# One key and value tile moved to split fp32r products, with a reordered start, in an early-fusion encoder layer on 8 cores

### What is the reference?

```python
h = jnp.tanh(x @ W1 + b1)                # token product, "hidden"
energy = h @ W2 + b2                     # "energies"
weights = softmax(energy, axis=1)        # over an axis of length 1; "logits", "weights"
x = x * weights
h = concatenate([x, txt_embedding])
n = layernorm(h)                         # "image_statistics", "scales", "scaled"
q, k, v = n @ Wq.T + bq, n @ Wk.T + bk, n @ Wv.T + bv      # "project"
k_phi = (exp(k @ orf.T / dk**.25 - |k|^2 / (2 sqrt(dk))) + eps) / sqrt(m)    # "score", "exp_k"
kv, ksum = einsum(k_phi, v), k_phi.sum(rows)                # "sums"
out = (q_phi @ kv) / (q_phi @ ksum) @ Wo.T + bo
h = h + out; h = h + low_rank_ffn(layernorm(h))
```

### What was edited?

- Tile 3 joins the tiles that multiply in fp32r parts. Only tile 3's half of chunk 1 is split: ScalarE makes the high part after the second tanh, VectorE the low part after the eviction of tile 1.
- The high part of the weights is made by ScalarE in two halves ahead of the first tanh instead of one piece after it. The low part is made by GpSimd in two halves, behind the text ids and ahead of the first `rstd`, instead of by VectorE before tile 4.
- The columns of chunk 0 are loaded ahead of the token weights.
- TensorE warms up on 7 blocks instead of 9, projects tile 0 ahead of the first token product, puts the energies of chunks 0 and 1 between the two halves of tiles 1 and 2, and makes the third token product between the transposes of tiles 0 and 1.
- VectorE makes the second logits between the evictions of tiles 0 and 1.

```diff
--- before.py
+++ after.py
@@ -38,7 +38,8 @@
 NORM_EPS = 1e-5
 
 
-SPLIT_FROM = 2
+SPLIT_FROM = 1
+FIRST_SPLIT = 3
 CHUNK_TILES = [[0, 1], [2, 3], [4, 5], [6, 7]]
 CHUNKS = len(CHUNK_TILES)
 OWN = 2
@@ -301,6 +302,9 @@
         def slot(g):
             return RING if g == TXT_TILE else g % RING
 
+        def split_cols(c):
+            return slice(tile_cols(max(FIRST_SPLIT, CHUNK_TILES[c][0])).start, CHUNK)
+
         def xT_chunk(c):
             return xT[:, KD * CHUNK * c:KD * CHUNK * (c + 1)]
 
@@ -330,8 +334,8 @@
                 sp.dma_start(xh[:, chunk_cols(c), :], xrow[:, chunk_cols(c), :]).then_inc(x_in[c], 16)
 
             sp.dma_start(kvw[:], kv_w).then_inc(kv_in, 16)
+            load_cols(0)
             sp.dma_start(tokw[:], tok_w).then_inc(tok_in, 16)
-            load_cols(0)
             load_rows(0)
             load_cols(1)
             load_rows(1)
@@ -423,7 +427,14 @@
                     pool.wait_ge(hbx_ready, t + 1)
                     nc.gpsimd.tensor_tensor(hb[0:r, t, :], hbx[0:r, t, :], bor[0:r, :], ALU.add).then_inc(hb_ready, 1)
 
+            def weights_lo(k):
+
+                pool.wait_ge(w_hi_ready, k + 1)
+                nc.gpsimd.tensor_tensor(wkv_parts[:, 1, k, :], wkv[:, k, :], wkv_parts[:, 0, k, :].bitcast(F32), ALU.subtract).then_inc(w_lo_ready, 1)
+
             text_ids()
+            weights_lo(0)
+            weights_lo(1)
             rstd(0)
             rstd(1)
             gather_txt()
@@ -511,9 +522,9 @@
                 act.wait_ge(scores_done, TURN_OF["q", hh] + 1)
                 nc.scalar.activation(qphi[:, hh * PPH:(hh + 1) * PPH, 0:N2], ps[:, S_BANK:S_BANK + PPH, 0:N2], ACT.Exp).then_inc(phi_ready, 1)
 
-            def weights_hi():
-                act.wait_ge(centred, KD)
-                nc.scalar.activation(wkv_parts[:, 0], wkv[:], ACT.Copy).then_inc(w_hi_ready, 1)
+            def weights_hi(k):
+                act.wait_ge(centred, k + 1)
+                nc.scalar.activation(wkv_parts[:, 0, k, :], wkv[:, k, :], ACT.Copy).then_inc(w_hi_ready, 1)
 
             def query_weights_hi():
                 act.wait_ge(centred, 2 * KD)
@@ -521,16 +532,19 @@
 
             def x_hi(c):
                 act.wait_ge(xT_in[c], 16)
-                nc.scalar.activation(x_parts[:, c - SPLIT_FROM, 0], halves(xT_chunk(c)), ACT.Copy).then_inc(x_hi_ready, 1)
+                cols = split_cols(c)
+                nc.scalar.activation(x_parts[:, c - SPLIT_FROM, 0, :, cols], halves(xT_chunk(c))[:, :, cols], ACT.Copy).then_inc(x_hi_ready, 1)
 
             spread_bias()
             act.wait_ge(tok_in, 16)
+            weights_hi(0)
+            weights_hi(1)
             hidden(0)
-            weights_hi()
             exp_logits(0)
             act.wait_ge(orf_in, 16)
             nc.scalar.activation(orf[:], orf_raw, ACT.Copy, scale=float(DK) ** -0.25).then_inc(orf_ready, 1)
             hidden(1)
+            x_hi(1)
             exp_logits(1)
             hidden(2)
             evacuate(0)
@@ -688,10 +702,6 @@
                                                              op0=ALU.mult, op1=ALU.add)
                 ins.then_inc(proj_ready, 1)
 
-            def weights_lo():
-                dve.wait_ge(w_hi_ready, 1)
-                nc.vector.tensor_tensor(wkv_parts[:, 1], wkv[:], wkv_parts[:, 0].bitcast(F32), ALU.subtract).then_inc(w_lo_ready, 1)
-
             def place_keys3():
                 dve.wait_ge(turned, T_OF[3] + 1)
                 dve.wait_ge(scores_done, TURN_OF["k", CHUNK_TILES[1][-1]] + 1)
@@ -704,8 +714,9 @@
 
             def x_lo(c):
                 dve.wait_ge(x_hi_ready, c - SPLIT_FROM + 1)
-                nc.vector.tensor_tensor(x_parts[:, c - SPLIT_FROM, 1], halves(xT_chunk(c)), x_parts[:, c - SPLIT_FROM, 0].bitcast(F32),
-                                        ALU.subtract).then_inc(x_lo_ready, 1)
+                cols = split_cols(c)
+                nc.vector.tensor_tensor(x_parts[:, c - SPLIT_FROM, 1, :, cols], halves(xT_chunk(c))[:, :, cols],
+                                        x_parts[:, c - SPLIT_FROM, 0, :, cols].bitcast(F32), ALU.subtract).then_inc(x_lo_ready, 1)
 
             def query_eps(hh):
                 dve.wait_ge(phi_ready, TURN_OF["q", hh] + 1)
@@ -722,15 +733,15 @@
             image_statistics(1)
             scaled(0)
             project(("kv", 0))
+            logits(1)
             project(("kv", 1))
-            logits(1)
+            x_lo(1)
             weights(1)
             scales(1)
             scaled(1)
             project(("kv", 2))
             project(("kv", 3))
             image_statistics(2)
-            weights_lo()
             x_lo(2)
             logits(2)
             weights(2)
@@ -905,15 +916,18 @@
                 else:
                     pe.wait_ge(proj_ready, READY_OF[before])
 
-            def project(g):
+            def project(g, between=None):
                 e, c = ("kv", g), CHUNK_OF[g]
                 bank_free(e)
-                if c >= SPLIT_FROM:
-                    pe.wait_ge(w_lo_ready, 1)
+                if g >= FIRST_SPLIT:
+                    pe.wait_ge(w_lo_ready, KD)
                     pe.wait_ge(x_lo_ready, c - SPLIT_FROM + 1)
                     project_parts(ps[:, rotation_bank(e), 0:2 * D], g, wkv_parts)
                     return
+                pe.wait_ge(xT_in[c], 16)
                 for k in range(KD):
+                    if k == 1 and between is not None:
+                        energies(between)
                     pe.wait_ge(centred, k + 1)
                     ins = nc.tensor.matmul(ps[:, rotation_bank(e), 0:2 * D], halves(xT_chunk(c))[:, k, tile_cols(g)], wkv[:, k, :],
                                            start=k == 0, stop=k == KD - 1)
@@ -1072,21 +1086,19 @@
                     ins.then_inc(ksum_done, 1)
 
             pe.wait_ge(ones_set, 1)
-            keep_busy(9 * P)
+            keep_busy(7 * P)
             pe.wait_ge(warm_set, 1)
             spread_bias()
             mean_of(wkv_sum, wkv_added, ps[:, MEAN_BANK, 0:2 * D]).then_inc(mean_done, 1)
+            project(0)
             hidden(0)
-            project(0)
-            energies(0)
-            project(1)
+            project(1, between=0)
             hidden(1)
-            project(2)
-            energies(1)
+            project(2, between=1)
             pe.wait_ge(idn_in, 16)
             turn(0)
+            hidden(2)
             turn(1)
-            hidden(2)
             project(3)
             score(0)
             turn(2)
```

### What did one profiled run look like?

How to read it: one execution, slowest core, us unless ns; L and a number is a source line. 1 busy time by engine, 2 the same in 40 slices (tenths; PEclk the granted TensorE clock), 3 DMA queues, 4 the chain that set the end, 5 groups by cost and what they waited for, 6 DMA issues and landing times.

```text
span 72.0 us, 1842 instructions; the slowest of 8 cores (70.3 to 72.0 us)
## 1 busy us (share of the span) xinstructions
PE 64.9 (90%) x746; PEld 45.6 (63%) x746; DVE 38.1 (53%) x116; ACT 30.2 (42%) x57; POOL 30.3 (42%) x44
## 2 busy tenths in 40 slices
PE   4998499999999999998999999999989899799740
PEld 4992446667578887774879767774554588675410
DVE  2030654997599779872993234520178868300260
ACT  0433072204754836068317175445524506279000
POOL 7100140300820051099999999999800004940000
PEclk9999999999999999999999999999999999999999
DMA  0986998999963000000000000000000000000022
GB/s 9 302 153 69 335 256 169 369 425 407 276 182 55 0 0 0 9 0 0 0 9 0 0 0 9 0 5 0 9 0 0 0 0 0 9 0 0 0 78 72
DMA packets 2810, 5.77 MB, mean 80 GB/s; under 512 B 457, under 2 KB 1233, under 8 KB 2674
## 3 DMA queue, kind: packets, MB, share of 16 engines
q1 hardware_dynamic: 2464, 5.45, 25.3%
q0 software_dynamic: 48, 0.13, 1.3%
q10 hardware_dynamic: 290, 0.07, 0.4%
HBM read 5.38 MB, written 0.27 MB: 79 GB/s over the span
## 4 chain that ended last, share of the span: by engine, by line
PE 76%; DMA 9%; DVE 4%; ACT 3%; issue 3%; SPq 1%; DVEq 0%
PE ps L925 11%; PE ps L918 10%; DMA xT<-in_xcol 9%; PE ps L1012 7%; PE ps L878 5%; PE ps L1017 5%; PE ps L1051 5%; PE ps L1185 4%; PE ps L1231 4%; ACT kphi L503 3%; PE ps L1227 3%; PE ps L1155 2%; PE ps L968 2%; PE ps L1038 2%; DVE res L852 2%
## 5 line engine op out<-in xcount | busy, mean ns | idle before, releaser
L503 ACT ACTIVATE kphi<-ps 128x1024 f32<-128x1024 f32 x8 | 8.2, 1030 | 11.3 <-PE ps L1017 11.3
L371 POOL TENSOR_TENSOR rs<-vw,mhalf 128x2 f32<-128x2 f32 (+1 forms) x5 | 3.8, 751 | 16.4 <-DVE vw L663 16.4
L401 POOL TENSOR_TENSOR ksum<-ksum,kphi 128x1024 f32<-128x1024 f32 x4 | 9.0, 2253 | 0.6
L918 PE MATMUL ps<-wkv,xT 128*128 128x512 f32 x16 | 7.6, 598 | 0.0
L678 DVE SCALAR_TENSOR_TENSOR kvt<-ps,sc,bkv 128x512 f32<-128x512 f32 x8 | 5.8, 746 | 2.3 <-PE ps L925 2.2
L925 PE MATMUL ps<-wkv_parts,x_parts 128*128 128x512 f32 x24 | 6.7, 413 | 0.0
L1012 PE MATMUL ps<-orf,ks 32*128 32x128 f32 x128 | 5.8, 296 | 0.1
L1012 PEld LDWEIGHTS ps<-orf,ks 32*128 32x128 f32 x128 | 4.3, 185 | 2.3 <-issue 1.5
L878 PE MATMUL ps<-xT,tokw 128*128 128x256 f32 x16 | 4.3, 390 | 1.2 <-DMA xT<-in_xcol 1.2
L1017 PE MATMUL ps<-orfw,ksq 32*128 32x128 f32 x128 | 5.1, 273 | 0.0
L859 PE MATMUL ps<-ones 128*128 128x128 f32 x18 | 4.2, 430 | 1.0 <-POOL ones L356 1.0
(11 more groups left out here) (145 smaller groups left out, 123.5 us busy)
## 6 DMA issues: line engine op xcount, KB each, us to landing
restw<-in_rest_w SPq DMA_DIRECT2D x1, 1348.0 KB, 10.9
xT<-in_xcol SPq DMA_DIRECT2D x4, 256.0 KB, 7.9
xh<-in_xrow SPq DMA_DIRECT2D x4, 256.0 KB, 8.2
kvw<-in_kv_w SPq DMA_DIRECT2D x1, 512.0 KB, 3.6
qryw<-in_qry_w SPq DMA_DIRECT2D x1, 384.0 KB, 9.1
outw<-in_out_w SPq DMA_DIRECT2D x1, 384.0 KB, 7.9
out<-res SPq DMA_DIRECT2D x2, 128.0 KB
tokw<-in_tok_w SPq DMA_DIRECT2D x1, 129.5 KB, 3.5
```

The lines of the kernel that those rows point to most:

```text
L371: nc.gpsimd.tensor_tensor(rs[:, cols], vw[:, 1, cols], mhalf[:, cols], ALU.pow).then_inc(rstd_ready, 1)
L401: nc.gpsimd.tensor_tensor(ksum[0:r], a, kphi[0:r, slot(g), :, :, 0:P], ALU.add).then_inc(ksum_ready, 2 if before == 1 else 1)
L503: nc.scalar.activation(by_pair, ps[0:r, S_BANK:S_BANK + PPH, 0:KD * P].rearrange("p j (k m) -> p j k m", k=KD), ACT.Exp).then_inc(phi_read ...
L918: ins = nc.tensor.matmul(ps[:, rotation_bank(e), 0:2 * D], halves(xT_chunk(c))[:, k, tile_cols(g)], wkv[:, k, :], start=k == 0, stop=k == ...
```

### How fast was the old version?

| | before |
|---|---|
| time, median of 3 runs | 74.89 us (74.08 to 75.43) |
| profiled execution, own time | 74.03 us |
| its span, slowest core | 72.0 us (cores 70.3 to 72.0) |
| TensorE busy | 64.9 us, 90% of the span |
| VectorE, ScalarE, GpSimd busy | 38.1, 30.2, 30.3 us |
| share of the chain that ended last | PE 76%, DMA 9%, DVE 4%, ACT 3% |
| granted clock, cores | 0.997 to 1.0 of full speed |

### Faster or slower?

Change in run time: +6.3%.

The kernel became slower. The changed kernel took 78.61 and 79.65 us, against 74.08 to 75.43 us before: ratio 1.063, 95% interval 1.048 to 1.079.

What follows compares the result with a forecast made beforehand. TensorE was taken to bound the kernel, nearly gapless after the first columns land at 7.98 us. 0.6 + 0.13 - 0.5, some 0.2 to 0.4 us off 74.89, gave 74.5 us, between 73.5 and 75.4; within 2% had chance 0.79.

Steps and rivals of the forecast that it cites:

- Start 0.6 us earlier: At the kernel's start, TensorE begins 0.6 us earlier, as the first columns land about 0.5 us sooner and centred weights come sooner.
- The shorter warm-up lets the mean be formed earlier: At the start, a shorter TensorE warm-up forms the weights' mean earlier, so centred weights, half there at about 7.7 us, come sooner.
- The clock falls: Rival at the start: longer idle before the columns halves the clock, first 2-3 us of products double, 76.6 us; slower chance 0.07.
- Tile 3 gains 0.13 us: Tile 3's product, made in parts, goes from 1.72 to 1.59 us, a gain of 0.13 us.
- Given back 0.5 us: First chunks: later energies and added VectorE work delay evictions of tiles 2 and 3 about 0.2 us; 0.5 us lost in all.
- The sum: Whole kernel: 0.6 + 0.13 - 0.5, taken as some 0.2 to 0.4 us off 74.89 us.
- The low part of the weights on GpSimd is off the path: Before tile 4, moving this work from VectorE costs GpSimd only free time; TensorE had not been waiting there; no gain counted.
- The shift is carried to the end unchanged: After the first chunks the order is as before, so the remaining 0.2 to 0.4 us gain lasts to the end.

### Why was the prediction wrong?

The prediction was 74.5 us, no change beyond 2%; the changed kernel took 78.61 and 79.65 us, 6.3% over the kernel before.

**The main cause is the start of the kernel, all three of its changes together.** With loads, warm-up and TensorE's first order put back and the rest of the change left in, the kernel took 74.82 and 75.06 us, beside 74.22 to 74.82 for the kernel before; in the mean of eight cores its span was 71.9 us, against 75.1 with the whole change and 71.3 before. So 3.2 of the 3.8 us are the start. The start of the scores of tile 1, in the mean of the cores of one profiled execution each, splits the loss: 3.93 us in all, of which 1.57 us went when only TensorE's order was put back into the changed kernel, 1.49 us came when only the loads and the warm-up were changed in the kernel before, and 0.75 us stayed with the whole start put back. That is 3.81 of 3.93 us. The pieces of the start:

- The 2 KB row of biases came later: the product that spreads it started at 5.13 us in the mean of the cores before and at 6.24 us after, and at 4.83 us with only the loads put back. In TensorE's program the mean of the weights stands behind the bias product.
- The warm-up ended sooner, so the later row met a gap of 1.94 us instead of 0.21. In six of eight cores the products behind it then took up to twice their time (on the slowest core the mean 1.89 instead of 1.02 us and tile 0's projection 3.75 instead of 1.88). These six cores spanned 74.8 to 76.4 us, the other two 73.0. On two of the six, the slowest among them, the bias product was fast and the clock fell behind it; on the slowest it stood at 0.50, 1.2 GHz, from about 7.5 to 14 us. On the other four every piece of the warm-up behind the first took 0.42 us, to the last, and the bias product 2.04 to 2.05 us: there the clock had not yet risen when the warm-up ended, and the gap followed. Late row and short warm-up together, put into the kernel before, cost 3.0% [2.2, 3.8]; alone, neither stood out of the spread of the times beside it (73.71 to 77.36 us), and the second scores began 0.84 and 0.40 us later.
- TensorE's first work on the rows became tile 0's projection, which needs the centred weights: an idle 0.95 us on every core, which the token product had filled before. With only this put back the loss fell from 6.3% to 3.6% [2.5, 4.6].

In the Trainium skill, "TensorE: Matmul & The Clock Gate", the section "Part 1: The HAM clock gate" says that the low clock is the resting state, that activity releases it, and that the same kernel differs from run to run in it. The trace agrees: the warm-up began slow on every core, and cores with the same program and gaps of 1.82 to 1.94 us went either way.

Point by point:

- *Start 0.6 us earlier.* This step failed, in sign and size: the first product on the rows came 2.6 us later in the mean (7.56 to 10.16 us). I read the start as bound by the columns, from a wait of 1.18 us on the slowest core. Three of eight cores waited for columns at all (0.46 to 1.18 us); on the other five the chain of warm-up or bias row, bias product and mean set the start, and one of them already waited 1.02 us for the bias row. In the changed kernel no core waited for columns. I priced what left the path and never asked what stood second on it. The projection put first added a wait of its own for the centred weights, 0.95 us, to which the sum gave no term.
- *The shorter warm-up lets the mean be formed earlier.* It failed: the bias row took the warm-up's place. With only the warm-up shortened the mean's product started at 6.28 us in the mean of the cores, against 6.33 before; with the whole change at 7.62 us.
- *The clock falls.* It was named as the strongest way to a slower kernel, with 76.6 us, and given 0.07. That products at the start double came true; the rest of it only in part. The idle time was ahead of the bias row and not ahead of the columns; a fall shows on two cores, while on four the clock had not risen; on the slowest core it stayed low for over 6 us and not two or three; and it came on top of a late row.
- *Tile 3 gains 0.13 us.* It held: 1.72 us before, 1.61 after, a gain of 0.11 us.
- *Given back 0.5 us.* The direction was right and the size too small. With the start put back the second score still began 0.75 us later than before (21.80 against 21.05 in the mean), although tile 3 was cheaper: the first energies stand half a projection later, and the transposes of tiles 0 and 3 wait 0.17 and 0.16 us for their evictions on the core that was looked at. That the one brings the other is argued and not tested. The rest of the change thus costs about 0.4 us by the time instead of nothing.
- *The sum.* 0.6 + 0.13 - 0.5 gives 0.23 us, or 74.7 us; the forecast of 74.5 took the far end of the stated 0.2 to 0.4 us. The miss does not hang on this.
- *The low part of the weights on GpSimd is off the path.* No wait of TensorE for it shows in the trace. *The shift is carried to the end unchanged.* It held: from the second score to the end the slowest core took 50.7 us before and 50.1 after.

Left open: why a 2 KB row on ScalarE's queue is 0.8 to 1.4 us later (0.8 us with the kernel before, 1.4 us with the changed one, both at 7 blocks) when 256 KB of columns take the place of 129.5 KB of token weights on the other queue. That it follows the order is shown; the way is only argued, as more bytes issued ahead of it. The Trainium skill, "DMA: Bandwidth & Descriptors", section "Queues, rings and completion order", says that a DMA engine takes turns between its queues packet by packet. By that rule the row waits for packets of the other queue and not for all its bytes; whether such turns make up 0.8 to 1.4 us no run here shows. Open too is what let two cores keep the full clock, and whether the gap or the missing blocks kept it low on the four where it had not risen: with only the loads put back, one core had a gap of 0.20 us and still a bias product of 2.04 us.

### What carries over to other kernels?

Before a gap is closed by moving its load, read on all cores, not only the slowest, which wait stands next: here a 2 KB row that hardly showed in the profile was the next gate, and the larger load moved ahead made it late. A warm-up has to reach the first real product on the worst core, so its end is to be read against the latest small load: with 9 blocks instead of 7 in the changed kernel, and nothing else, long products went from six cores to three. Whether it has raised the clock is read from the lengths of its own last pieces. Work that needs nothing prepared belongs ahead of work that waits for another engine: here it took away 0.95 us of idle time, and tile 1's scores began 1.57 us sooner.

### What did the runs show of the hardware?

- The eight cores of one run differ at the start by more than the change was to gain: the bias row's product began between 5.39 and 7.12 us in the changed kernel, between 4.63 and 5.81 before. The time is that of the slowest core.
- Behind a warm-up of 3.3 us, idle gaps of 1 to 2 us went either way: with the loads put back a core had a gap of 1.04 us and then 2.04 us for a 1.10 us product, and with the whole change a gap of 1.94 us left one core's product at 1.10 us. Behind 9 blocks in the changed kernel it was the same: gaps of 1.05 and 1.38 us left the bias product at 1.10 us, gaps of 1.04 and 1.33 us were followed by 2.05 us.
- A warm-up of 3.3 us ended with its products still slow on five of eight cores (0.42 us for the last piece) and just sped up on three (0.30 to 0.34 us).
- In four of six cores with products of twice the length the view of the granted clock read 1.00.
- Two changes whose losses were each lost in the spread of the times cost 3.0% together. In the start of tile 1's scores they had cost 0.84 and 0.40 us alone, and 1.49 us together.
